# A hybrid layer stack: FFN normalisation in pieces of 256 tokens of both batches

## The edit

In the two FFN calls the normalisation is done in four pieces, each of 256 tokens of both batches (512 columns, as a chunk). The centred pieces lie in banks 3 to 6, and all variances go to bank 7. Pieces 0 and 1 come first; the variances of pieces 2 and 3 stand between the first projections, and their squares, inversions and scales between the first steps of group 0 on ScalarE and VectorE. GpSimd waits for a piece only ahead of the first group that reads it, and TensorE waits for the last piece ahead of the first transposes. The order of the first projections changes too. The normalisations of linear attention and of RWKV stay.

```diff
--- before.py
+++ after.py
@@ -191,6 +191,54 @@
         def ln_gpsimd(pool, n):
             pool.wait_ge(ln_done, NCH * (n + 1))
 
+
+        PIECE = N // NCH
+        piece_bank, piece_var = [ps[3], ps[4], ps[5], ps[6]], ps[7]
+
+        def piece(buf, i, first):
+            return buf[:, :, first + i * PIECE:first + (i + 1) * PIECE]
+
+        def both(flat):
+            return flat.rearrange("p (b n) -> p b n", b=B)
+
+        def piece_steps(n):
+            base = NCH * n
+
+            def centre_piece(pe, i):
+                if i == 0:
+                    x_ready[n](pe, NCH - 1)
+                pe.matmul(both(piece_bank[i]), centre, piece(xT, i, 0), start=True, stop=True).then_inc(ln_centred, 1)
+
+            def square_piece(act, i):
+                act.wait_ge(ln_centred, base + i + 1)
+                if i >= 2:
+                    act.wait_ge(ln_var, base + i - 1)
+                act.activation(ln_sqr[:, i % 2, :], piece_bank[i], ACT.Square).then_inc(ln_squared, 1)
+
+            def piece_variance(pe, i):
+                pe.wait_ge(ln_squared, base + i + 1)
+                if i >= 1:
+                    pe.wait_ge(ln_logged, base + i)
+                pe.matmul(piece_var, mean, ln_sqr[:, i % 2, :], start=True, stop=True).then_inc(ln_var, 1)
+
+            def invert_piece(act, i):
+                act.wait_ge(ln_var, base + i + 1)
+                if i >= 2:
+                    act.wait_ge(ln_done, base + i - 1)
+                act.activation(ln_inv[:, i % 2, :], piece_var, ACT.Ln, bias=eps_col[:, 0:1]).then_inc(ln_logged, 1)
+                act.wait_ge(ln_logged, base + i + 1)
+                act.activation(ln_inv[:, i % 2, :], ln_inv[:, i % 2, :], ACT.Exp, scale=-0.5).then_inc(ln_scaled, 1)
+
+            def scale_piece(dve, i):
+                dve.wait_ge(ln_scaled, base + i + 1)
+                dve.tensor_tensor(piece(y0, i, 1), both(piece_bank[i]), both(ln_inv[:, i % 2, :]), ALU.mult)\
+                    .then_inc(ln_done, 1)
+
+            def piece_in(eng, i):
+                eng.wait_ge(ln_done, base + i + 1)
+
+            return centre_piece, square_piece, piece_variance, invert_piece, scale_piece, piece_in
+
         def normalise(n, eng):
 
             {nc.tensor: ln_tensor, nc.scalar: ln_scalar, nc.vector: ln_vector, nc.gpsimd: ln_gpsimd}[eng](eng, n)
@@ -310,7 +358,7 @@
         def run_ffn(call, n):
             ffn(nc, t_in, sb, ps, F, call, y0, y_done, ident, centre, mean, identB, eps_col, cols, at_least,
                 wqkv, mask, rot, ld_tab, ld_qkv, tab_done,
-                lambda eng: normalise(n, eng))
+                piece_steps(n))
 
         run_ffn(0, 1)
         rwkv(nc, t_in, sb, sem, bank, ps, xT, y0, cols, r_x,
@@ -963,7 +1011,7 @@
 
 
 def ffn(nc, t_in, sb, ps, S, call, y0, y_done, ident, centre, mean, identB, eps_col, cols, at_least,
-        wqkv, mask, rot, ld_tab, ld_qkv, tab_done, normalise):
+        wqkv, mask, rot, ld_tab, ld_qkv, tab_done, pieces):
 
 
 
@@ -971,6 +1019,7 @@
 
 
     G0 = call * NG
+    centre_piece, square_piece, piece_variance, invert_piece, scale_piece, piece_in = pieces
     with ExitStack() as stack:
         def s(name, shape, dt=F32):
             return sb(f"{name}_{call}", shape, dt, stack)
@@ -1251,15 +1300,22 @@
                     turn_qk(g, 0)
                     attend(g - 1, 0)
 
-                normalise(pe)
+                centre_piece(pe, 0)
+                centre_piece(pe, 1)
+                piece_variance(pe, 0)
+                centre_piece(pe, 2)
+                centre_piece(pe, 3)
+                piece_variance(pe, 1)
                 pe.wait_ge(ld_qkv, 16)
                 pe.wait_ge(ld_tab, 16 * (3 + 2 * DEPTH))
                 pe.wait_ge(S["set_up"], 4 * (call + 1))
-                project(0, 0, (0, 1))
+                project(0, 0)
+                piece_variance(pe, 2)
                 project(0, 1, (0, 1))
-                project(0, 0, (2,))
+                piece_variance(pe, 3)
                 project(0, 1, (2,))
                 project(1, 0, (0,))
+                piece_in(pe, 3)
                 turn_qk(0, 0)
                 project(1, 0, (1,))
                 similar(0, 0)
@@ -1507,10 +1563,18 @@
                     softmax(g - 1, 1, (1,))
                     copy_qk(g, 0)
 
-                normalise(act)
+                act.preload_act_table_set(EXP_SET)
+                square_piece(act, 0)
+                square_piece(act, 1)
+                invert_piece(act, 0)
+                invert_piece(act, 1)
                 square_qk(0, 0)
+                square_piece(act, 2)
+                invert_piece(act, 2)
                 norms(0, 0)
                 square_qk(0, 1)
+                square_piece(act, 3)
+                invert_piece(act, 3)
                 copy_qk(0, 0)
                 square_qk(1, 0)
                 norms(0, 1)
@@ -1772,15 +1836,18 @@
                     give_out(g - 3)
                     rotate(g, 1, 1)
 
-                normalise(dve)
+                scale_piece(dve, 0)
+                scale_piece(dve, 1)
                 dve.wait_ge(S["set_up"], 4 * (call + 1))
                 dve.wait_ge(tab_done, 6 * DEPTH)
                 rotate(0, 0, 0)
                 rotate(0, 0, 1)
                 norms(0, 0)
                 copy_values(0, 0)
+                scale_piece(dve, 2)
                 rotate(0, 1, 0)
                 rotate(0, 1, 1)
+                scale_piece(dve, 3)
                 norms(0, 1)
                 copy_values(0, 1)
                 rotate(1, 0, 0)
@@ -1938,6 +2005,8 @@
 
                 def take_in(g, last=None):
                     par, at1 = g % 2, g % NT * P
+                    if g < NT and g % 2 == 0:
+                        piece_in(pool, g // 2)
                     w(pool, "qkv_done", 2 * g - 2)
                     if last:
                         w(pool, *last)
@@ -1982,7 +2051,6 @@
                 pool.tensor_copy(upper[:, :, 0:WIN], mask[:, NT * WIN:(NT + 1) * WIN].unsqueeze(1)
                              .to_broadcast([P, 2, WIN])).then_inc(S["set_up"], 1)
                 pool.wait_ge(S["set_up"], 4 * (call + 1))
-                normalise(pool)
                 take_in(0)
                 take_in(1, ("h_in", 2))
                 edge(0)
```

## The program it belongs to

```python
x = x + attn_a(layernorm(x))
x = x + ffn(layernorm(x))
x = x + rwkv(layernorm(x))
x = x + ffn(layernorm(x))

def layernorm(x, eps=1e-5):
    m = mean(x); v = var(x)              # over the 128 features
    return (x - m) / sqrt(v + eps)

def ffn_layer(x, ...):                   # twice in each ffn
    h = shift_token(x)                   # half of the features from the token before
    q, k, v = split(h @ wqkv, 3)         # 8 heads of 64
    q = l2norm(q) * qs; k = l2norm(k) * ksc
    q, k = rotary_xpos(q, k)
    x = x + local_attention(q, k, v) @ wo   # windows of 64 tokens
    h = shift_token(x)
    h = normalise(h) * lg + lb
    a, g = split(h @ w1 + b1, 2)
    return x + (a * gelu(g)) @ w2 + b2
```

## The kernel as it stood

| | |
|---|---|
| median of 3 runs | 1170.55 us (1164.42 to 1173.08) |
| the profiled execution, its own time | 1168.4 us |
| its span in the trace | 1166.6 us |
| TensorE matmul busy | 1049.0 us (90%) |
| VectorE busy | 827.4 us (71%) |
| ScalarE busy | 824.6 us (71%) |
| GpSimd busy | 584.4 us (50%) |
| mean granted TensorE clock | 0.964 of full speed |

### Its profile

How to read it: one execution, slowest core, us unless ns; L and a number is a source line. 1 busy time by engine, 2 the same in 40 slices (tenths; PEclk the granted TensorE clock), 3 DMA queues, 4 the chain that set the end, 5 groups by cost and what they waited for, 6 DMA issues and landing times. The chain is left out here.

```text
span 1166.6 us, 32264 instructions
## 1 busy us (share of the span) xinstructions
PE 1049.0 (90%) x12472; PEld 734.3 (63%) x12472; DVE 827.4 (71%) x1458; ACT 824.6 (71%) x2301; POOL 584.4 (50%) x477
## 2 busy tenths in 40 slices
PE   8779999989987999999999986527999999999896
PEld 3367776667753777777776763202677777777674
DVE  3456775657757888888878645693878888888664
ACT  5545554445556889899888776743888988889784
POOL 2633341433466756766666530243866666676450
PEclk9979999999999999999999899768999999999898
DMA  2695343044000110101101000000201001110001
GB/s 76 155 214 169 57 57 56 2 56 57 3 28 19 38 38 19 38 20 41 44 20 38 19 2 19 0 0 28 50 26 32 25 21 47 38 38 20 19 20 37
DMA packets 31309, 49.15 MB, mean 42 GB/s; under 512 B 4196, under 2 KB 19512, under 8 KB 30904
## 3 DMA queue, kind: packets, MB, share of 16 engines
q1 hardware_dynamic: 31160, 47.09, 18.0%
HBM read 22.96 MB, written 7.34 MB: 26 GB/s over the span
## 5 line engine op out<-in xcount | busy, mean ns | idle before, releaser
L1102 PE MATMUL bank<-wqkv,h 128*128 128x512 f32 x384 | 193.4, 619 | 11.1 <-POOL h L1041 6.6
L1962 POOL TENSOR_TENSOR prob<-prob,p_inv 128x1024 f32<-128x1024 f32 x64 | 121.4, 1897 | 131.8 <-DVE p_inv L1697 131.6
L1431 ACT ACTIVATE prob<-bank,neg_max 128x128 f32<-128x128 f32 x512 | 180.7, 376 | 5.7 <-DVE neg_max L1691 4.9
L1949 POOL TENSOR_TENSOR rot_b<-rot_a,rot_b 128x1024 f32<-128x1024 f32 x64 | 151.1, 2361 | 31.1 <-DVE rot_b L1678 31.1
L1955 POOL TENSOR_TENSOR rot_a<-rot_b,qk_scale 128x1024 f32<-128x1024 f32 x64 | 121.9, 1905 | 68.2 <-ACT qk_scale L1421 67.9
L466 POOL TENSOR_TENSOR feat_k<-x_ext 128x504 f32<-128x504 f32 x56 | 65.4, 1169 | 142.2 <-PE bank L766 142.1
L1431 ACT ACTIVATION_READ_ACCUMULATOR prob<-bank,neg_max 128x1 f32 x512 | 110.1, 215 | 0.0
L1677 DVE TENSOR_TENSOR rot_a<-bank,rot 128x512 f32<-128x512 f32 x128 | 87.6, 685 | 25.9 <-ACT qk_sq L1409 24.8
L1102 PEld LDWEIGHTS bank<-wqkv,h 128*128 128x128 f32 x384 | 65.7, 194 | 62.6 <-issue 47.6
L902 DVE SCALAR_TENSOR_TENSOR sq_diag<-sq,square 128x512 f32<-128x512 f32 x64 | 64.2, 1003 | 55.3 <-ACT sq L870 54.7
L854 ACT ACTIVATE f_main<-bank,square 128x512 f32<-128x512 f32 x56 | 38.5, 687 | 88.8 <-PE bank L778 88.8
(11 more groups left out here) (191 smaller groups left out, 2803.0 us busy)
## 6 DMA issues: line engine op xcount, KB each, us to landing
v_mix<-v_nat SPq DMA_DIRECT2D x64, 256.0 KB, 3.7
parts_dram<-part SPq DMA_DIRECT2D x16, 384.0 KB, 5.7
q_stack<-parts_dram SPq DMA_DIRECT2D x48, 128.0 KB, 4.8
k_stack<-parts_dram SPq DMA_DIRECT2D x48, 128.0 KB, 7.7
rot<-in_rot SPq DMA_DIRECT2D x2, 1024.0 KB, 6.8
wqkv<-in_wqkv SPq DMA_DIRECT2D x1, 1536.0 KB, 13.2
w<-in_w SPq DMA_DIRECT2D x4, 341.0 KB, 3.2
x_tok<-in_x SPq DMA_DIRECT2D x4, 256.0 KB, 3.8
```

The costliest lines, as they stand in the source:

```text
L1102: last = pe.matmul(bank[:, :], h[:, par, b, :], wqkv_flat[:, bass.ds(layer1 + k * INNER, INNER)], start=True, stop=True)
L1431: last = act.activation(prob[:, b, hd, :], sim_bank[half][:, hh * P:(hh + 1) * P], ACT.Exp, bias=neg_max[:, b, half, hh:hh + 1], accum_out ...
L1949: pool.tensor_tensor(rot_b[:, b, :], rot_a[:, b, :], rot_b[:, b, :], ALU.add)\
L1962: pool.tensor_tensor(prob[:, b], prob[:, b], p_inv[:, b, :].unsqueeze(2).to_broadcast([P, HEADS, P]), ALU.mult)\
```

## Timing with the edit

New time over old: 0.9937, so faster.

The changed kernel took 1162.56 us (median of 20 runs, 1155.14 to 1166.28), the kernel before 1169.69 us (20 runs, 1164.42 to 1173.98). The ratio is 0.9937 with a 95% interval of 0.992 to 0.9954: 7.1 us, or 0.6%, faster. The forecast was 1164 us in a range of 1158 to 1170.

A forecast was written before the change was run, and what follows sets the result against it. The prediction saw a ramp with hardly any overlap at both FFN calls' heads, GpSimd waiting for all four chunks. Gains of 4.8 and 0.8 us, part given back, left 3.1 us per call, 6.2 in all: 1164 us, range 1158 to 1170.

The forecast's parts named there:

- The start: Head of both FFN calls: first projection 4.8 us earlier, as groups 0 and 1 then need only piece 0's scale.
- The clock: First query and key projections: faster matmuls after less than a microsecond of TensorE idleness, 0.8 us more.
- What is given back: First transposes wait for piece 3's scale: some 5.5 us won at the second squares, 3.1 us per call at the transposes.
- The rest of the call: Behind the first transposes in each FFN call: everything should shift by as much, 3.1 us per call, 6.2 us for two.
- The other side: Piece 3's variance on TensorE, held by ScalarE, delays transposes: 1.5 us lost per call, 1173.5 us; slower by over 1% 0.04.

## Review

### Why the prediction was right

**The main cause.** The kernel got 7.1 us faster because GpSimd no longer waits for the whole normalisation before it copies the tokens of the first group. With the kernel's pieces all ahead of the projections, waiting for each piece separately took 1158.81 us (0.9916 of the kernel before), and waiting for the last piece took 1169.49 us (1.0001); nothing else in the program differed between the two. In the changed kernel the first projection starts 6.28 us after the first centring product of the call where it started after 11.05 us.

**The start.** The forecast put the first projection 4.8 us earlier, because the first scale came 4.8 us ahead of the last one and a piece has the size of a chunk. Measured were 4.77 us in both calls.

**The clock.** The forecast counted 0.8 us more at the second pair of squares of queries and keys, because the first projections would no longer run at half speed. They ran at a granted clock of 0.54 before and 1.00 after. With the old normalisation and three products that nobody reads, put on TensorE only to keep it busy, these squares came 1.16 us earlier in the first call, and the first scores (products of keys and queries) 1.16 and 1.19 us earlier in the two calls. In the changed kernel 5.78 - 4.77 = 1.0 us was won between the start and these squares. So the term was somewhat too small, and by the run with the extra products the clock makes about 30% of the lead over the kernel before, 3.78 and 4.07 us, that the changed kernel has at the first scores. The Trainium skill, in "TensorE: Matmul & The Clock Gate", section "Part 1: The HAM clock gate", says that a gate sets TensorE's clock by how busy the engine has been recently. The trace agrees, with 3.56 us for four matmuls after 3.25 us of idleness and 1.96 for the same four after 0.67.

**What is given back.** The forecast had 5.5 us won at the second pair of squares and 3.1 at the first transposes, because piece 3 is squared behind those squares and the transposes wait for its scale. Measured were 5.78 us at the squares and 3.42 at the row that the forecast took for the transposes, 2.4 us lost as forecast. But that row is the load of their first weights, which in the kernel before ran 0.43 us ahead of them. The transposes themselves came 3.84 us earlier and the first scores 3.78, so 2.0 us were lost. The mechanism is the one forecast: TensorE waits 2.22 us for the square of piece 3, and 0.45 us more for its scale.

**The rest of the call.** The forecast let the lead stand to the end. It does: the stretch from the output projection of the second group to that of the thirteenth takes 226.43 us in both calls of both kernels. In the first call 0.6 us is lost ahead of it, where TensorE waits 0.62 us for the first residual sum of VectorE; the second call has no such wait, and why isn't shown. The leads that are carried, 3.22 and 4.04 us, make 7.3 us, against 6.2 forecast and 7.1 measured between the medians. As the ends of equal calls differ by more than 1 us, that the last two agree so closely is in part chance.

**What the forecast did not ask.** It took the placing of pieces 2 and 3 between the first projections as given, with the loss that it brings. The early start does not need it: with all pieces ahead of the projections, and a bank for each variance, the first projection loses 1.4 us of its lead, but the first scores come 4.27 and 4.45 us earlier than before instead of 3.78 and 4.07, and the output projection of the second group 4.29 and 4.45 us instead of 3.22 and 4.04. Set into the order of group 0, the square of piece 3 on ScalarE and its variance on TensorE make that group wait (the 2.22 us above). Set ahead of it, the late pieces delay its first squares (9.10 us behind the first centring product, 7.41 in the changed kernel), but nothing of theirs stands in its way behind that.

**The other side.** The forecast named piece 3's variance, held by ScalarE until the transposes come too late, as the way to a slower time. The hold is there (2.22 us), but the transposes still come 3.84 us earlier.

### What to carry to other kernels

Ahead of a software pipeline, cut the stage that feeds it so that its first piece holds all that the first group needs, and wait for pieces, not for the stage: putting one wait for the whole stage back cost the whole gain of 0.8%. Whether the other pieces should stand ahead of the first group or between its steps is a separate question; look which engine the first group waits for, as an instruction of a later piece that has to wait holds up what stands behind it in that engine's order (2.22 us on TensorE here). A ramp's gain is worth what is left of it where the steady part begins, so read the lead there, not at the first instruction.

### What the runs showed of the hardware

The end of an FFN call is not equally long every time, though it does the same work. Late in each call TensorE waits 3.9 us for GpSimd, and the eight matmuls behind the wait, transposes of probabilities, took 1.97 us in the first call of the kernel before and 1.36 in that of the changed one. The row in the timeline of the kernel before:

```profile
642.86 1.97 PE L1154 MATMUL bank<-square,prob 128*128 128x128 f32 x8 [3.91 <-POOL prob L1962]
```

And in that of the changed kernel:

```profile
635.18 1.36 PE L1203 MATMUL bank<-square,prob 128*128 128x128 f32 x8 [3.90 <-POOL prob L2031]
```

The granted clock of the 27 us around it was 0.87 and 0.94. From the output projection of the thirteenth group to the last addition the ten calls in the five traces took 71.4 to 73.3 us. The three with a clock of 0.87 in the 27 us behind that projection took 72.9 to 73.3 us: both calls of the kernel before and the second of the changed one. The other seven, all at 0.94, took 71.4 to 71.9. How soon the full clock came back differed between equal calls, so a difference of 1 to 2 us per call between two single profiles can come from there alone. The same section of the Trainium skill says that the number of slow matmuls at the start of a kernel varies from run to run. These calls show the like behind a wait, three at 0.87 and seven at 0.94.

The length of the last wait does not tell by itself whether the clock falls. The wait of 2.22 us that the changed kernel has for piece 3 did not lower it. The stretch with it in the first call shows 1.00 (the columns are the stretch, its length, busy time and instructions of PE, PEld, DVE, ACT and POOL, granted clock, DMA share, GB/s):

```profile
352.10:355.26 3.16, 0.96 (x2) 0.49 (x3) 2.63 (x6) 2.07 (x5) 2.71 (x2) 1.00 0.01 3
```

With all pieces ahead of the projections and GpSimd waiting for the last one, it fell to the lower level behind waits of only 0.60 and 1.20 us:

```profile
366.48:368.15 1.67, 1.67 (x3) 0.70 (x4) 1.67 (x3) 0.00 (x0) 1.42 (x5) 0.62 0.00 0
367.90:369.90 2.00, 2.00 (x10) 1.95 (x9) 1.36 (x2) 0.59 (x2) 2.00 (x2) 0.50 0.00 0
```

What stays open: the profiled execution of the changed kernel reached its first FFN call 4.5 us earlier than that of the kernel before (339.83 against 344.30), in linear attention, which the change doesn't touch. In the other traces the call began at 344.01, 345.87 and 348.59 us, so such differences come without it, but what makes them is open.
